# Store of the last routing weights moved to SyncE, and the last routing interleaved with the shared expert's first units

## What was changed

The last store of weights leaves ScalarE's list and stands in SyncE's, behind the loads of the shared expert's rows. In the lists of ScalarE, TensorE and VectorE the steps of units 2 to 5 are written in another order among the last routing's steps; on TensorE the products `place(14)` now stand within unit 4, between `up_first` and `up_second`, and `place(15)` behind `turn_shared(5)`. The same instructions are issued, apart from two waits for `s_h2_out` that VectorE gets ahead of the experts.

```diff
--- before.py
+++ after.py
@@ -599,6 +599,10 @@
             for n in range(RING + 1, FRONT):
                 sp.wait_ge(s_T, n)
                 load_shared(n, n)
+            begin, n = ROUTES[NR - 1]
+            sp.wait_ge(s_wts, NR)
+            sp.dma_start(h2_dram[begin * P:(begin + n) * P, D:D + E].rearrange("(t p) e -> p t e", p=P),
+                         wts[:, 0:n, :]).then_inc(s_wts_out, 16)
             with sp.Fori(0, E // 2 - 1) as i:
                 for p in range(2):
                     e = i * 2 + p
@@ -960,12 +964,15 @@
             hidden_hi(0, 0)
             logits_out(b)
             step(0, 0)
-            store_weights(4)
-            for n in range(1, FRONT - 2):
-                step(n, n % 2)
-                if n <= 2:
-                    for half in range(2):
-                        weigh(13 + n, half)
+            step(1, 1)
+            gates(3, 1)
+            rows_hi(4, 0)
+            for half in range(2):
+                weigh(14, half)
+            hidden_hi(3, 1)
+            for half in range(2):
+                weigh(15, half)
+            step(3, 1)
             up_hi(0, 0, 1)
             step(FRONT - 2, 0)
             up_hi(1, 1, 1)
@@ -1368,12 +1375,17 @@
             count(4)
             turn_shared(3)
             down(1, 1, sh_d_hi[0], sh_d_lo[0])
+            up(3, 1, sh_gu_hi, sh_gu_lo)
+            turn_shared(4)
+            down(2, 0, sh_d_hi[0], sh_d_lo[0])
+            up_first(4, 0, sh_gu_hi, sh_gu_lo)
             pe.wait_ge(s_posr, 5)
-            for n in range(2, FRONT - 2):
-                up(n + 1, 1 - n % 2, sh_gu_hi, sh_gu_lo)
-                place(12 + n)
-                turn_shared(n + 2)
-                down(n, n % 2, sh_d_hi[n // (NSH // B)], sh_d_lo[n // (NSH // B)])
+            place(14)
+            up_second(4, 0, sh_gu_hi, sh_gu_lo)
+            up_third(4, 0, sh_gu_hi, sh_gu_lo)
+            turn_shared(5)
+            place(15)
+            down(3, 1, sh_d_hi[0], sh_d_lo[0])
 
             def expert_up(e, p):
                 pe.wait_ge(s_gul, e + 1)
@@ -1888,29 +1900,33 @@
             for n in range(10, 18):
                 route(4, n)
             shared_out(0, 0)
+            hidden(2, 0)
             for n in range(18, COUNTED):
                 route(4, n)
-            hidden(2, 0)
-            for n in range(COUNTED, ROUTED):
+            rows_lo(3, 1)
+            for n in range(COUNTED, 28):
                 route(4, n)
+            hidden_lo(2, 0)
+            shared_out(1, 1)
+            for n in range(28, ROUTED):
+                route(4, n)
+            hidden(3, 1)
             hot(14, 0)
             hot(14, 1)
-            rows_lo(3, 1)
-            hidden_lo(2, 0)
-            shared_out(1, 1)
-            hidden(3, 1)
+            rows_lo(4, 0)
+            shared_out(2, 2)
             collect(14)
             hot(15, 0)
             hot(15, 1)
-            rows_lo(4, 0)
             hidden_lo(3, 1)
-            shared_out(2, 2)
             hidden(4, 0)
             collect(15)
             finish_slots()
             rows_lo(5, 1)
             hidden_lo(4, 0)
             shared_out(3, 3)
+            for p in range(2):
+                dve.wait_ge(s_h2_out[p], 16 * (NT // 2))
             dve.wait_ge(s_wts_out, 16 * NR)
             up_lo(0, 0)
             step(FRONT - 2, 0, 0, FRONT % RING)
```

## The computation

```python
h = _layernorm(x) * (1 + cb) + sb
topk_idx, topk_w = _route(h, router_weight, e_bias)      # 8 experts of 64, by groups
pos = jnp.cumsum(oh, axis=0) - oh                        # place of each token in its expert
buf = zeros(E, CAP, H).at[flat_e, p].add(x[rows] * valid)
g, u = einsum(buf, w_gate), einsum(buf, w_up)
y = einsum(silu(g) * u, w_down)
moe_out = zeros(n, H).at[rows].add(y[flat_e, p] * topk_w * valid)
out = moe_out + silu(x @ sh_gate) * (x @ sh_up) @ sh_down
x = x + gb * out
```

## Where the time went without the edit

| | us |
|---|---|
| time, median of 3 runs (lowest to highest) | 1252.39 (1251.06 to 1252.5) |
| the profiled execution's own time | 1249.28 |
| its span | 1247.4 |
| TensorE busy in the span | 1142.9 |
| VectorE busy in the span | 984.0 |
| ScalarE busy in the span | 757.8 |
| GpSimd busy in the span | 496.4 |

### One profiled run, no edit

One profiled execution on the slowest core, in us unless ns is written; L12 is line 12 of the kernel. 1 busy time (PEld: TensorE's weight loads), 2 busy tenths in 40 slices (PEclk: granted clock), 3 DMA queues, 4 the chain that ended last, 5 costly groups with the idle time before them and its releaser, 6 DMA issues.

```text
span 1247.4 us, 25397 instructions
## 1 busy us (share of the span) xinstructions
PE 1142.9 (92%) x8828; PEld 871.5 (70%) x8828; DVE 984.0 (79%) x1893; ACT 757.8 (61%) x1499; POOL 496.4 (40%) x375
## 2 busy tenths in 40 slices
PE   8989999999998888999898899999999999999970
PEld 4455556555565545555557799999999999999960
DVE  4678786866548888685757698898999999999978
ACT  3456455556665535545653477777787878777720
POOL 1123111121222211111010248888888887788630
PEclk9999999999999989999999899999999999999985
DMA  9470000000000000003004179999999999999977
GB/s 349 171 293 1 1 18 2 9 10 1 14 10 9 10 13 10 1 9 112 22 21 122 44 222 298 296 305 297 299 292 297 300 300 297 297 306 292 310 161 269
DMA packets 77166, 189.93 MB, mean 152 GB/s; under 512 B 11496, under 2 KB 12136, under 8 KB 76832
## 3 DMA queue, kind: packets, MB, share of 16 engines
q1 hardware_dynamic: 44256, 112.01, 25.6%
q0 software_dynamic: 28672, 71.32, 23.9%
q10 hardware_dynamic: 4160, 5.58, 1.3%
HBM read 136.36 MB, written 52.51 MB: 151 GB/s over the span
## 4 chain that ended last, share of the span: by engine, by line
PE 58%; DVE 16%; POOL 7%; issue 6%; DVEq 5%; DMA 5%; ACT 3%; SPq 0%; ACTq 0%; POOLq 0%
PE ps L1296 14%; PE ps L1335 8%; PE ps L1115 7%; POOL acc_dram L704 5%; PE ps L1145 4%; PE ps L1033 4%; PE ps L1100 4%; PE ps L1065 4%; DMA acc_dram<-y,slots 3%; PE ps L1282 3%; DVE nmax L1542 3%; POOL xg L689 3%; PE ps L1085 2%; DVE xres L1941 1%; PE ps L1005 1%
## 5 line engine op out<-in xcount | busy, mean ns | idle before, releaser
L704 POOL DMA_INDIRECT acc_dram<-y,slots x128 | 247.8, 1936 | 77.7 <-issue 48.5
L1542 DVE TENSOR_REDUCE nmax<-ps 128x1 f32<-128x512 f32 (+3 forms) x304 | 191.3, 657 | 90.8 <-PE ps L1069 50.8
L813 ACT ACTIVATE probs<-ps 128x512 f32<-128x512 f32 (+1 forms) x320 | 159.1, 554 | 85.4 <-PE ps L1100 84.3
L655 POOL TENSOR_SCALAR_AFFINE_SELECT probs<-probs 128x512 f32<-128x512 f32 x64 | 44.4, 695 | 378.6 <-ACT probs L813 378.5
L689 POOL DMA_INDIRECT xg<-h_dram,slots x128 | 133.5, 1043 | 90.6 <-DVE slots L1733 46.9
L1065 PE MATMUL ps<-kpad,qpT 128*128 128x512 f32 (+3 forms) x384 | 147.1, 450 | 15.2 <-DVE nmax L1542 13.2
L1296 PE MATMUL ps<-x_hi,e_gu_hi 128*112 128x256 f32 (+1 forms) x768 | 120.1, 278 | 0.0
L1296 PE MATMUL ps<-x_hi,e_gu_lo 128*112 128x256 f32 (+1 forms) x768 | 119.6, 278 | 0.0
L1100 PE MATMUL ps<-qT,kT 98*128 98x512 f32 (+1 forms) x320 | 114.0, 433 | 5.7 <-ACT probs L813 5.5
L1744 DVE TENSOR_TENSOR e_gu_lo<-e_gu,e_gu_hi 128x1408 fp32r<-128x1408 f32 x64 | 103.8, 1623 | 8.3 <-issue 6.8
L1296 PE MATMUL ps<-x_lo,e_gu_hi 128*112 128x256 f32 (+1 forms) x768 | 109.9, 279 | 0.0
(11 more groups left out here) (223 smaller groups left out, 2351.2 us busy)
## 6 DMA issues: line engine op xcount, KB each, us to landing
e_gu<-in_gate_up SPq DMA_DIRECT2D x64, 704.0 KB
e_d<-in_w_down SPq DMA_DIRECT2D x64, 224.0 KB
acc_dram<-h SPq DMA_DIRECT2D x2, 4608.0 KB, 25.9
e_d<-in_w_down SPq DMA_DIRECT2D x64, 128.0 KB
wmod_b<-in_wmod SPq DMA_DIRECT2D x2, 2048.0 KB, 22.2
xg<-h_dram SPq DMA_DIRECT2D x16, 256.0 KB, 5.9
acc_a<-acc_dram SPq DMA_DIRECT2D x8, 512.0 KB, 9.1
acc_b<-acc_dram SPq DMA_DIRECT2D x8, 512.0 KB, 7.5
```

The costliest lines, as they stand in the source:

```text
L704: pool.indirect_dma_start(out=acc_dram[a], out_offset=bass.IndirectOffsetOnAxis(ap=slots[:, at:at + 1], axis=0), in_=y[e % 2][:, h, :], in ...
L813: act.activation(probs[:, n % PROBS, 2 * pr:2 * pr + 2, off:CW], unit_bank(2 * n + pr)[:, :, off:CW], ACT.Exp).then_inc(s_exp, 1)
L1542: dve.tensor_reduce(nmax[:, 1 if lo else 0, first:first + heads], max_view(n, heads, hi - lo), AX.X, ALU.max, negate=True).then_inc(s_max, 1)
```

## Forecast, written ahead of the run

The prediction took VectorE's making of the slots to bound the start of the routed experts, with TensorE busy all the time afterwards. A 5.7 us gain less 0.5 us gave 1252.4 - 5.2 = 1247.2 us, range 1244.8 to 1250.8.

## On the chip

Change in run time: -0.36%.

The changed kernel took 1248.3 us (median of 8 runs, 1246.65 to 1250.76) against 1253.12 us of the kernel before (8 runs beside them, 1251.06 to 1254.02). The ratio is 0.9964 with a 95% interval of 0.9953 to 0.9975: 4.5 us less, 3.1 to 5.9.

A forecast was written before the change was run, and what follows sets the result against it.

The forecast's parts named there:

- That the slots set the first gather, and the gather the end: Start of routed experts: VectorE writes the slots at 708.38, first gathered rows land at 714.90, steady state follows unchanged.
- and by nothing else: End of the kernel: it should move by as much as the first gather does, TensorE being busy 50.00 of 50 us afterwards.
- The sum: First shared output to slots: 20 us at best instead of 25.72, gain 5.7, less 0.5; 1252.4 - 5.2 = 1247.2 us.
- both terms: Up to the slots: VectorE's 17.00 us of work plus an estimated 3 us between instructions; 0.5 us wait for unit 4's gates.
- The two moments that the prediction names: Shared units: unit 2's gates can run at about 681, and TensorE starts unit 3 about 2 us earlier.
- That the store on ScalarE stood in the way: ScalarE's list: the store waits 7.7 us for the last weights, with unit 2's gates and later steps queued behind it.
- That unit 4's gates would suffer: Near the end of the window: unit 4's products now have the one-hot products within them; 0.5 us taken off the gain.
- The way to no gain that was named: Units 3 and 4: TensorE's lower clock costs some 10 us, about 4 in slack; time near 1253 us; no separate chance.

## Afterwards

### Why the prediction was right

Main cause: the end follows the moment at which VectorE has written the slots for the first gather of routed rows, and in the kernel before VectorE stood idle on the way there. Its list put it three times before the gates of a shared unit, 6.4 us in all, with other work left behind them: unit 2's gates were held up by the store on ScalarE, unit 3's by a low part that VectorE's own list made late. From the end of the first shared output to the slots it worked 17.00 of 25.72 us; after the change it works 17.03 of 20.10 us. That is 5.6 us, and the time fell by 4.5 us (3.1 to 5.9).

- That the slots set the first gather, and the gather the end: shown. With the step that makes the slots put behind three other steps of VectorE, and all else as in the changed kernel, the slots came 3.21 us later and the time was back at that of the kernel before (ratio 1.0006, 0.9993 to 1.0019). The prediction let the end move by as much as the gather "and by nothing else", which says too much: before the change TensorE waited for the first gather only 0.79 us, so its own units had to come earlier as well, and they did, by 6.14 us in the stretch. It does not name this second path; the new order of VectorE's list, which feeds TensorE, moved both.
- The sum: the window from the end of the first shared output to the slots was to shrink from 25.72 us to an estimated 20 us of VectorE's work and gaps and 0.5 us of wait for unit 4's gates, a gain of 5.2 us, from 1252.4 to 1247.2 us. These 20.5 us measured 20.10 us, with gaps of 3.07 us in all, 0.4 us of them the wait for those gates, so both terms were near and the gaps a little overestimated. Measured from the last routing's first step to TensorE's first turn of a routed expert's rows the gain was 5.54 us (43.52 to 37.98). The two moments that the prediction names came out too: unit 2's gates ran 9.60 us after the last routing's first step (685.10 - 675.50), which is 681.1 us on the clock of the trace before, and TensorE started unit 3 2.0 us earlier in the stretch.
- That the store on ScalarE stood in the way: right, but it is the smaller half. ScalarE waited 7.7 us for the weights, and with the store moved alone the stretch fell by only 1.34 us (42.18 us) and the time by 0.9 us, less than its interval. That is about the 1.29 us that VectorE stood before unit 2's gates. VectorE's list still had the routing steps and the one-hot compares ahead of unit 3's low part, and TensorE waited 3.9 us for that. The new order of the lists brought the other 4.2 us; by the lists, it needs ScalarE to reach unit 2's gates before it waits for the weights, which was not tried. SyncE itself adds nothing: with the store back on ScalarE, but behind unit 2's steps, the stretch was 38.04 us. The Trainium skill (PSUM — Partial Sum Buffer, Engine vs sequencer instructions) calls the queues of ScalarE and VectorE strict FIFO (first in, first out); the trace agrees, with one wait of 7.7 us that held gates whose products were done (they ended at 681.1 us, the gates ran at 685.48). The Trainium skill (Trainium Kernel Development and Optimization, Key Constraints) also says that transfers issued from several engines share the same 16 DMA engines, so that only issue time is saved; 38.04 against 37.98 us agrees.
- That unit 4's gates would suffer from the one-hot products placed within the unit: they wait 0.4 us, and the place is worth more than that. With these products behind the unit, VectorE waited 2.5 us for them and the stretch was 2.36 us longer, though there TensorE's own list, slowed by a wait and a granted clock of 0.57 behind it, ended together with the gather.
- The way to no gain that was named, TensorE's clock staying at the lower level from unit 3 on, did not happen: before, the granted clock was 0.77 in 685 to 700 us, around waits of 1.8 and 2.4 us of TensorE; after, no wait of TensorE in the stretch up to the slots is longer than 1.14 us, and the granted clock from the end of the first shared output to the slots is 1.00. How much of the gain is the clock was not tested by itself. An estimate: unit 3's 20 products behind the wait of 2.4 us took 3.95 us before, and the same 20 of unit 4 took 2.61 us at a granted clock of 1.00 in the kernel with the one-hot products behind unit 4, so about 1.3 us of the wait for unit 3's gates is the clock.
- Why 4.5 and not 5.5 us of time: the code ahead of the stretch is the same in all kernels, yet its end lay between 671.47 and 676.34 us in six traces, one of each kernel, and the eight runs of the changed kernel alone spread over 4.1 us (1246.65 to 1250.76). The interval of 3.1 to 5.9 us holds 5.54; whether some tenths were lost behind the stretch is open.

### What to carry to other kernels

In a handover from one stage to the next, find the one value that the next stage waits for and compare the busy time of the engine that makes it with the length of the window; the difference is the most that a new order of its list can give. Then look how far behind the next-latest path is: here TensorE's own units came 0.79 us ahead of the gather, and had to be moved too. A blocked engine can be worth far less than its wait shows: the 7.7 us of ScalarE gave 1.3 us by themselves. When single profiles scatter by more than the effect, measure between two marks on either side of the change, and trust the many timed runs for the total.

### What was not expected of the hardware

A wait of TensorE costs more than its length. After 5.85 us without work TensorE stood at the lower of its two clocks, 1.2 of 2.4 GHz (granted clock 0.50 from 712 to 718 us, in the kernel with the slots behind three other steps), and the turn and the products with down that follow took 5.33 us instead of 3.24 us, 2.1 us on top of the wait. After a wait of 3.9 us, in the kernel with the store moved alone, the granted clock was 0.57 in the next 4 us. After the wait of 1.39 us in the changed kernel the turn took 1.07 us, at full clock.

The length of the wait alone does not tell. After 1.82 us in the kernel before, the granted clock was 0.50 from 688 to 691 us, and after 1.51 us in the kernel with the one-hot products behind unit 4 it was 0.57 in the 4 us from 707 us on; after 1.48 us in the kernel with the store on ScalarE, later in its list, it was 1.00 from 714 to 718 us. What else decides it stays open.

The part ahead of the change, with the same code in all kernels, ended up to 4.9 us apart in the six traces (671.47 to 676.34 us), as much as the whole effect. With one trace of each kernel, what comes from the execution and what from the kernel was not separated.
